# Shared experts: VectorE adds a block's result to x one unit earlier

### Which function is being tuned?

```python
def _swiglu(x, w1, w3, w2):
    return jax.nn.silu(x @ w1) * (x @ w3) @ w2
...
capacity = math.ceil(N * K / n_experts * 1.25)
...
out = jnp.zeros_like(flat).at[idxs.reshape(-1)].add(ys.reshape(-1, Dx))
shared = jax.vmap(lambda w1, w3, w2: _swiglu(flat, w1, w3, w2))(sw1, sw3, sw2)
out = out + shared.mean(0)
...
x = x + _L0_ffn_ref(_layernorm(x, axis=-1), ...)
```

### What does the change do?

VectorE adds the finished block q - 1 to x at the second unit of block q (m == 1) and no longer at the third (m == 2). In VectorE's order the four additions now stand ahead of the second unit's gated product, the first unit's low part, and the second unit's search or placement step. Nothing else is changed; the last block is still added at the end of the pass.

```diff
                 def block_(q, last=False):
                     for m in range(HC):
                         u = q * HC + m
-                        if m == 2 and due(q):
+                        if m == 1 and due(q):
                             add(q - 1)
                         dve.wait_ge(silu, u + 1)
                         dve.tensor_tensor(sg[:, m, :], sg[:, m, :], hb[m % 2][:, 1, :], ALU.mult).then_inc(gated, 1)
```

### What does the profiler show before the change?

How to read it: one execution, slowest core, us unless ns; L and a number is a source line. 1 busy time by engine, 2 the same in 40 slices (tenths; PEclk the granted TensorE clock), 3 DMA queues, 4 the chain that set the end, 5 groups by cost and what they waited for, 6 DMA issues and landing times. The chain is left out here.

```text
span 2746.4 us, 39056 instructions
## 1 busy us (share of the span) xinstructions
PE 2279.7 (83%) x13112; PEld 1645.0 (60%) x13113; DVE 1892.5 (69%) x3482; ACT 1222.2 (45%) x2912; POOL 371.1 (14%) x390
## 2 busy tenths in 40 slices
PE   4899999999999998558889799999647878841698
PEld 3555555555555555347778699999434444431577
DVE  6788888888888788575555355554757888778333
ACT  3554444444444444221112255554546777731133
POOL 0000000000000000020007522220641011000244
PEclk8999999999999999778899899999768999975799
DMA  3666666666666667310000444442772212042132
GB/s 101 147 143 149 147 151 152 149 145 145 152 153 151 146 142 163 100 58 0 0 1 1 102 127 126 130 132 67 158 178 54 47 24 46 1 154 92 57 94 65
DMA packets 133255, 284.99 MB, mean 104 GB/s; under 512 B 28776, under 2 KB 67675, under 8 KB 133100
## 3 DMA queue, kind: packets, MB, share of 16 engines
q1 hardware_dynamic: 114903, 238.21, 36.3%
q0 software_dynamic: 16464, 44.18, 6.7%
q10 hardware_dynamic: 1733, 0.64, 0.1%
HBM read 87.90 MB, written 37.09 MB: 46 GB/s over the span
## 5 line engine op out<-in xcount | busy, mean ns | idle before, releaser
L457 ACT ACTIVATE probs<-tile,neg_max 128x1178 f32<-128x1178 f32 x256 | 318.6, 1245 | 473.5 <-DVE neg_max L546 473.5
L546 DVE TENSOR_REDUCE neg_max<-tile 128x1 f32<-128x1178 f32 x256 | 351.3, 1373 | 159.2 <-PE tile L293 159.0
L333 PE MATMUL out_acc<-probsT,v_pair 128*64 128x256 f32 (+1 forms) x2560 | 383.0, 399 | 28.9 <-DMA probsT<-probs_blocks 28.9
L555 DVE STREAM_TRANSPOSE probs_blocks<-probs 128x1152 f32<-128x1152 f32 x256 | 341.7, 1335 | 0.0
L292 PE MATMUL tile<-k_high_low,q_high_twice 128*128 128x512 f32 (+1 forms) x768 | 289.9, 378 | 7.4 <-ACT probs L457 7.4
L293 PE MATMUL tile<-k_high_low,q_low 128*128 128x512 f32 (+1 forms) x768 | 250.9, 357 | 0.0
L333 PEld LDWEIGHTS out_acc<-probsT,v_pair 128*64 128x64 f32 (+1 forms) x2560 | 141.9, 135 | 163.4 <-issue 84.9
L292 PEld LDWEIGHTS tile<-k_high_low,q_high_twice 128*128 128x128 f32 x768 | 145.1, 189 | 118.9 <-issue 89.9
L2171 ACT ACTIVATE c_exps<-c_s,c_neg_max 128x154 f32<-128x154 f32 x512 | 192.3, 403 | 30.5 <-DVE c_neg_max L2218 28.2
L1617 DVE TENSOR_TENSOR ex_gated<-ex_gated,ex_h 128x256 f32<-128x256 f32 (+1 forms) x128 | 62.3, 486 | 145.8 <-ACT ex_gated L1574 145.8
L293 PEld LDWEIGHTS tile<-k_high_low,q_low 128*128 128x128 f32 x768 | 146.6, 191 | 23.2
(11 more groups left out here) (446 smaller groups left out, 5512.1 us busy)
## 6 DMA issues: line engine op xcount, KB each, us to landing
probsT<-probs_blocks SPq DMA_DIRECT2D x768, 144.0 KB, 3.7
probsT<-probs_blocks SPq DMA_DIRECT2D x256, 160.0 KB, 3.0
ex_stage<-in_L_ffn_ew SPq DMA_DIRECT2D x48, 512.0 KB, 3.8
y_rows<-ex_y POOLq DMA_DIRECT2D x16, 640.0 KB, 3.2
q_stack<-q_hi SPq DMA_DIRECT2D x16, 512.0 KB, 8.9
w_stage<-in_L_ffn_W SPq DMA_DIRECT2D x16, 512.0 KB, 3.8
x_sb<-in_x SPq DMA_DIRECT2D x4, 1024.0 KB, 13.7
xn_rows<-ln_rows SPq DMA_DIRECT2D x8, 512.0 KB, 2.8
```

The costliest lines, as they stand in the source:

```text
L333: ins = pe.matmul(outp[h * DH:(h + 1) * DH, 0:256], v[0:rows(c), (t // 4) % 2, c, h * DH:(h + 1) * DH], pT[0:rows(c), t % 2, :, c, 2 * h:2 ...
L457: act.activation(probs[:, n % PROBS, 0:KEYS], tile[(5 * t + j) % 2][:, 0:KEYS], ACT.Exp, bias=neg_max[:, t % 2, j:j + 1], accum_out=sums[: ...
L546: dve.tensor_reduce(neg_max[:, t % 2, j:j + 1], tile[(5 * t + j) % 2][:, 0:KEYS], AX.X, ALU.max, negate=True).then_inc(maxed, 1)
L555: dve.transpose(pb[:, t % 2, :, 0:KC - 1, j, :].rearrange("p b c r -> p c b r"), probs[:, n % PROBS, 0:(KC - 1) * P].rearrange("p (c b r) ...
```

### How long did it take before?

| | us |
|---|---|
| median of 3 runs | 2746.29 |
| lowest to highest | 2744.89 to 2747.22 |
| the profiled execution's own time | 2748.14 |
| its span in the profile | 2746.4 |
| first shared pass, start to start | 1203 to 1391 |
| second shared pass, about | 1391 to 1546 |

### Did it help?

The kernel now needs 1.6% less time.

| | us |
|---|---|
| before, median of 4 runs | 2745.59 (2740.35 to 2747.22) |
| after, median of 4 runs | 2700.88 (2700.54 to 2701.58) |
| ratio after / before | 0.9836, 95% interval 0.9823 to 0.9848 |
| span of the profiled execution | 2746.4 before, 2699.2 after |

A forecast was written before the change was run, and what follows sets the result against it. PE was taken as the limit in the first shared pass, standing still once per block. Savings of 20 + 19 + 1 = 40 us gave 2706 us; the stated prediction was 2707 us, range 2700 to 2727.

The forecast's parts named there:

- Its mechanism for the first shared pass: First shared pass: PE waits seven times, 25.4 us together, for VectorE's add; adding one unit earlier removes most of it.
- The wait: First shared pass, before the back product: standing falls from 3.63 to 0.75 us a block, saving 20 us in seven.
- The clock: First shared pass, after each stop: 5.37 us at granted clock 0.50 would halve, saving 2.7 us each, 19 in seven.
- the other outcome: First shared pass: the shorter stop still brings the clock down, so only about 20 us are saved, 2726 us.
- The second pass: Second shared pass: already at clock 1.00; add moves beneath another hidden product, 0 to 3 us saved among placement's units.
- its slower case: Both shared passes: the add ahead of the gated product stops PE, giving 2755 us; chance of slower 0.02.
- The strongest way to slower: First pass: 1.4 us stops, 15.6 us saved; second: 0.7 us stops in seven blocks, 24 us lost; 2755 us.

### Why was the prediction right, and where it was off?

The prediction was 2707 us with a range of 2700 to 2727, faster; 2700.88 us was measured, less than 1 us above the lower end of the range. It had added up 40 us of gain, and 44.7 us came. Its mechanism for the first shared pass held, with two terms a little off. What it counted for the second pass did not hold.

**The cause, shown.** In the first shared pass TensorE (PE) stood for 3.5 to 3.65 us in each of seven blocks. It needed the y accumulator in PSUM for the new block, and that was released only by VectorE's add of the old block's result to x, which VectorE did one unit (a quarter of a block) later than it could. After each stop PE ran at half clock for a while, 5.37 us in the block that was measured. The change removed both: a block went from 23.96 to 18.27 us. With the change in the first pass alone the kernel took 2709.85 us, against 2747.01 us before on that chip; with the change in the second pass alone it took 2741.24 us. By the traces, 38.9 of the 47.2 us between the two spans lie in the first pass.

**The wait, 2.9 us a block predicted.** The prediction set a new wait of 0.75 us against the old stop of 3.63 us. Behind the earlier add, VectorE would be late with the low half, the low part of the gated product that PE multiplies back into y. Its reason for the size was that the add of 1.40 us is longer than VectorE's 1.15 us of idle time in a unit; that explains only 0.25 us of the 0.75, and for the rest it gave none. The trace fits that wait: the back product, the matmuls into y, started 0.1 us after the low half ended. It is shorter than predicted. With the old order kept and the stop filled with matmuls that nobody reads, a block took 21.42 us at full clock, so the wait's own share of the gain is 21.42 - 18.27 = 3.15 us, 0.25 us more than predicted. In a further kernel, with the add late in the second unit, two blocks ran at full clock with PE busy for 17.79 us; against 18.27 us after the change, 0.48 us of standing are left in a block and not 0.75.

**The clock, 2.7 us a block predicted.** It was taken as half of the 5.37 us that PE ran at a granted clock of 0.50 after a stop. The filled stop measures it: 23.96 - 21.42 = 2.54 us, with the granted clock at 1.00 and the wait for the add as before. The trace after the change gives 2.52 us for the 19 matmuls behind the place of the stop, 5.64 us before and 3.12 us after. At twice the granted clock they took 55% of the time and not half of it, so the term was a little too large. The errors of the two terms nearly cancel, which is luck: 5.6 us a block predicted, 5.69 measured. That the clock would come back with so short a stop was open in the prediction, which priced the other outcome at 2726 us; the granted clock of the blocks after the change, 1.00, settles it. The Trainium skill, "TensorE: Matmul & The Clock Gate", section "What's actually happening", says of the PE clock that "the default state is throttled, and activity releases the throttle". This case agrees: matmuls without any use, in the stop, held the granted clock at 1.00. The two levels seen are 0.50 (1.2 GHz) and 1.00 (2.4 GHz).

**The whole first pass.** Seven blocks of 5.69 us make 39.8 us; 38.9 us were measured from the pass's first hidden product (the matmuls that form a unit's features) to its last add. At the pass's end, where no hidden product is left to cover VectorE, PE waits for 1.20 and 0.30 us in both kernels. Before, the next 4 us ran at a granted clock of 1.00, after the change at 0.58, and VectorE waited 3.89 us for the last y in place of 2.39. This is no fixed price of the change: with the change in the first pass alone the same two waits were followed by a clock of 1.00, and VectorE waited 2.40 us. The end of the pass was not in the sum.

**The second pass, the step that failed.** The prediction said that this pass ran at full clock already and counted 0 to 3 us, 1 us in the sum; 5.8 us were measured in the traces, and 5 us by the run with that pass alone. It had read the clock from a window that began at 1436 us, behind the first blocks. Ahead of it, from 1421 to 1430 us, PE stood for another 3.65 us for the same add, here with steps of the tokens' placement ahead of it, and the next 10 us ran at a mean clock of 0.83, which by estimate cost 1.7 us. Two smaller stops for the add, of 1.09 and 0.43 us, went away too. The later blocks of that pass, which run as a loop, did get longer, as the prediction had feared for its slower case, but only by 0.3 us each (16.85 to 17.17 us from add to add). There PE had not waited for the add before, and now the back product starts 0.1 us after the low half ends, as it does in the last six blocks of the pass. By estimate the pass gains 3.65 + 1.5 + 1.7 = 6.9 us and loses at most 6 x 0.3 = 1.8 us, which fits the 5.8 us measured. The strongest way to slower, a fall of the clock at each of these blocks, did not come about: the clock there was 1.00.

The two passes together gained 38.9 + 5.8 = 44.7 us between the two traces. That this is the difference of the medians to the tenth is chance: the spans of the same two executions differ by 47.2 us, of which 2.5 us lie outside the two passes.

### What carries over to other kernels?

Where a single accumulator is handed back by another engine, put the release into that engine's program at the point where its operand becomes complete, ahead of the work that is not yet due. Here a release one unit late, of the 4.6 us that a unit takes after the change, stopped the producer for 3.65 us. Price a stop of PE by the idle time and by the slow stretch behind it (here 3.15 and 2.54 us of each block), and read the granted clock block by block, over all of a pass, before calling a stage free of it. To separate the two, fill the stop with matmuls that nobody reads: what the time then gives back is the clock.

### What was not expected of the hardware?

With the add moved only to late in the second unit, in the first pass alone, the kernel took 2724.88 us and PE's stops were 1.96 us long. Such a stop lowered the clock in four of six blocks and left it in two, some 1.5 us a block apart, though the stops and the work around them were alike. The fall did not come at a fixed place either. Behind one of these stops the first 2 us ran at a mean clock of 0.85 and the next 2 us at 0.50; behind another the first 2.6 us were already at 0.59. What decides this stays open. With the old order kept, filling PE's stops with useless matmuls saved 17 us of the kernel's time without any of its waits getting shorter.
